# Shorter first normalisation groups, sums moved into the combining, weights' lower halves moved ahead, and at most four row sends under way

## What was changed

`NEXT` starts with two groups of two tiles in place of one of four, so the group numbers shift by one. The square roots of the first group move from ScalarE to GpSimd. `weights_lo` moves ahead of norm 0's differences, norm 1's rows are dealt to ScalarE and VectorE in another order, and `x + norm(x)` moves from GpSimd's four passes beside norm 1 to `add_norm` (VectorE, batches 0 to 3) and `combine` (GpSimd, the others). The ramp's instructions are reordered on all engines. A row send waits until the fourth one ahead of it has landed.

```diff
-    NEXT = ((0, 4), (4, 4), (8, 8), (16, 8), (24, 8))
+    NEXT = ((0, 2), (2, 2), (4, 4), (8, 8), (16, 8), (24, 8))
...
+        def landed(n):
+            return moe[0].rows[n % 4], 16 * (BT * len(range(n % 4, NBLK, 4)) + n // 4 + 1)
...
-                for g in range(NG):
-                    pool.wait_ge(l.hi, NG + g + 1)
-                    pool.tensor_tensor(group(xres, g), group(xres, g), group(xn, g), ALU.add).then_inc(l.added, 1)
...
             def combine(f):
+                link(pool.tensor_tensor(two(xres, f), two(xres, f), two(xn, f), ALU.add))
                 pool.wait_ge(moe[0].ygath[f % 4], 64 * (f // 4 + 1))
...
+                        n = TOPK * t + k
+                        if n >= 4:
+                            pool.wait_ge(*landed(n - 4))
                         pool.indirect_dma_start(
...
             moe_rows()
-            for f in range(4):
-                if f == 2:
-                    pool.wait_ge(moe[0].ygath[1], 64)
-                fetch_y(f)
+            fetch_y(0)
+            fetch_y(1)
+            next_root(0)
             pool.memset(negmax, 0.0).then_inc(Att.zeroed, 1)
+            pool.wait_ge(moe[0].ygath[1], 64)
+            fetch_y(2)
+            next_root(1)
+            fetch_y(3)
             pool.wait_ge(moe[0].last, 2)
             fetch_y(4)
-            next_root(1)
+            next_root(2)
             pool.wait_ge(moe[0].y, 2 + NBLK + NS)
-            for g in range(2, len(NEXT)):
+            for g in range(3, len(NEXT)):
...
# TensorE, attn_start
-                project(body1, 1)
                 for s in range(16):
                     score(0, 0, s, 0)
                     score(0, 0, s, 1)
-                    if s in (4, 6, 8):
-                        stack(body1, ("Q0", "Q1", "K0")[s // 2 - 2], 1)
+                    if s == 1:
+                        next_turn(1)
+                    if s == 3:
+                        project(body1, 1)
+                    if s in (6, 8, 10):
+                        stack(body1, ("Q0", "Q1", "K0")[s // 2 - 3], 1)
...
# VectorE, norm
-                norm_rows(0)
-                norm_rows(2)
-                for g in range(NG):
-                    lo(g)
+                half = GT // 2
+                norm_rows(range(GT)).then_inc(l.norm, 1)
+                if r == 0:
+                    norm_rows(range(2 * GT, 3 * GT)).then_inc(l.norm, 1)
+                    weights_lo()
+                    for g in range(NG):
+                        lo(g)
+                else:
+                    norm_rows(range(GT, GT + half))
+                    lo(0)
+                    norm_rows(range(GT + half, 2 * GT)).then_inc(l.norm, 1)
+                    norm_rows(range(3 * GT, 3 * GT + half))
+                    lo(1)
+                    lo(2)
+                    norm_rows(range(3 * GT + half, T)).then_inc(l.norm, 1)
+                    lo(3)
...
+            def add_norm(h):
+                ts = slice(2 * CB * h, 2 * CB * (h + 1))
+                dve.wait_ge(moe[0].y, 2 + moe[0].ahead)
+                dve.tensor_tensor(xres[:, ts, :], xres[:, ts, :], xn[:, ts, :], ALU.add).then_inc(Ln.added, 1)
...
             def next_first():
                 next_stats(0)
                 next_var(0)
-                next_rstd(0)
+                shared_result(0, NS - 3)
+                shared_result(0, NS - 2)
                 next_rows(0)
+                next_lo(0)
+                combine_gathered(1)
                 shared_result(0, NS - 1)
-                next_lo(0)
+                next_stats(1)
+                next_var(1)
...
                     if b in (0, 4, 8) and s % 2 == 0:
-                        next_tile(b // GB + 2, s // 2)
+                        next_tile(b // GB + 3, s // 2)
...
             def attn_start(body, body1):
                 qk_lo(body, 0)
-                for f in (2, 3):
-                    combine_gathered(f)
-                next_stats(1)
-                next_var(1)
-                qk_lo(body1, 1)
                 next_rows(1)
+                combine_gathered(2)
                 for s in range(16):
                     maximum(0, s)
-                    if s == 2:
+                    if s == 0:
                         next_lo(1)
+                    if s == 5:
+                        qk_lo(body1, 1)
+                    if s == 6:
+                        combine_gathered(3)
+                    if s == 8:
+                        next_stats(2)
+                        next_var(2)
+                    if s == 12:
+                        next_rows(2)
+                    if s == 14:
+                        next_lo(2)
```

More of the change, by code:

```diff
@@ L306, in build @@
             var = sem("n_var")
-            std = sem("n_std")
             rstd = sem("n_rstd")
@@ L337, in build @@
             padded = sem("p_padded")
-            sent = sem("p_sent")
             load = [sem(f"p_load{v}") for v in range(4)]
@@ L370, in __init__ @@
                     self.rows_out = sem("m0_rows_out")
-                    self.gath = [sem(f"m0_gath{u}") for u in range(4)]
+                    self.rows = [sem(f"m0_rows{u}") for u in range(4)]
                     self.ygath = [sem(f"m0_ygath{u}") for u in range(4)]
@@ L501, in attention @@
                 kinds = names(b, output, ahead, project, project)
-                group = b // GB + 2 if b % GB == 1 and b < LAST - 2 else None
+                group = b // GB + 3 if b % GB == 1 and b < LAST - 2 else None
                 split = sum(t <= CB * (b + 2) for t, _ in NEXT)
@@ L622, in load_blocks @@
                 sp.wait_ge(Post.padded, 16 * (E + 1))
-                sp.wait_ge(Post.sent, 16 * TOPK * T)
+                for n in range(TOPK * T - 4, TOPK * T):
+                    sp.wait_ge(*landed(n))
                 def fetch(n, v, row):
@@ L747, in moe_rows @@
             def moe_rows():
-                m, l = moe[0], Ln
-                for g in range(NG):
-                    pool.wait_ge(l.hi, NG + g + 1)
-                    pool.tensor_tensor(group(xres, g), group(xres, g), group(xn, g), ALU.add).then_inc(l.added, 1)
+                m = moe[0]
                 for u in range(4):
@@ L766, in fetch_rows @@
                                                 bass.IndirectOffsetOnAxis(ap=tok_i[:, n:n + 1], axis=0))\
-                            .then_inc(m.gath[f % 4], 16)
+                            .then_inc(m.rows[f % 4], 16)
                 pool.wait_ge(m.rows_out, 16 * NG)
@@ L863, in post_send @@
                     for k in range(TOPK):
+                        n = TOPK * t + k
+                        if n >= 4:
+                            pool.wait_ge(*landed(n - 4))
                         pool.indirect_dma_start(
                             region_dram, bass.IndirectOffsetOnAxis(ap=slot_i[:, k, t:t + 1], axis=0),
-                            hl[:, t, :], None).then_inc(Post.sent, 16)
+                            hl[:, t, :], None).then_inc(moe[0].rows[n % 4], 16)
             def send_results():
@@ L880, in _ @@
             moe_rows()
-            for f in range(4):
-                if f == 2:
-                    pool.wait_ge(moe[0].ygath[1], 64)
-                fetch_y(f)
+            fetch_y(0)
+            fetch_y(1)
+            next_root(0)
             pool.memset(negmax, 0.0).then_inc(Att.zeroed, 1)
+            pool.wait_ge(moe[0].ygath[1], 64)
+            fetch_y(2)
+            next_root(1)
+            fetch_y(3)
             pool.wait_ge(moe[0].last, 2)
             fetch_y(4)
-            next_root(1)
+            next_root(2)
             pool.wait_ge(moe[0].y, 2 + NBLK + NS)
-            for g in range(2, len(NEXT)):
+            for g in range(3, len(NEXT)):
                 first = NEXT[g][0] // CB
                 for f in range(first, first + GB):
-                    if f == first and g > 2:
+                    if f == first and g > 3:
                         pool.wait_ge(Next.combined, f - 7)
@@ L903, in _ @@
                 next_rows(g)
-                if g == 3:
+                if g == 4:
                     post_rows(0)
@@ L1102, in turn @@
                     if r == 0:
-                        pe.wait_ge(m.gath[u], 16 * BT * (i + 1))
+                        pe.wait_ge(m.rows[u], 16 * BT * (i + 1))
                     else:
@@ L1199, in moe_blocks, with next_turn @@
                         up_shared(n + 2)
[L1201 to L1209, removed]
+            def next_turn(b):
+                pe.wait_ge(Next.lo, b + 1)
+                for c in range(CB):
+                    for h in range(2):
+                        o = c * 2 * P + h * P
+                        last = pe.transpose(TB[b][:, o:o + P], hl[:, 2 * b + c, h * D:(h + 1) * D], ident16[:, :])
+                last.then_inc(Next.turned, 1)
             def attn_fill(body, name):
@@ L1437, in _ @@
             moe_blocks(0)
-            next_turns()
+            next_turn(0)
             pe.wait_ge(slots_made, 1)
```

(80 more changed lines are left out.)

## The program it belongs to

```python
x = x + attn_a(layernorm(x))     # "mix": Q * mean(K * V), rows of Q and K normalised
x = x + ffn(layernorm(x))        # first mixture of experts
x = x + attn_b(layernorm(x))     # softmax attention, 16 heads of 8, over 256 rows of a batch
x = x + ffn(layernorm(x))        # second mixture of experts

def ffn(x):                      # 8 experts, the two likeliest of a token
    p = softmax(x @ gate_w + gate_b)
    values, indices = top_k(p, 2)
    return x + mlp_shared(x) + sum(weight[k] * mlp[indices[k]](x) for k in range(2))
```

## Baseline

| what | before |
|---|---|
| median of 3 runs (lowest to highest) | 800.58 us (795.21 to 800.62) |
| the profiled execution, its span | 798.38 us, 796.6 us |
| busy share PE, PEld, DVE, ACT, POOL | 83%, 60%, 78%, 67%, 60% |
| chain that ended last, by engine | PE 53%, DVE 27%, ACT 10%, issue 5%, POOL 2% |
| GpSimd gathers of results (L779) | x64, 965 ns mean |
| GpSimd row sends (L864) | x64, 988 ns mean |
| granted clock 84 to 106 us, 300 to 317 us | 0.50, 0.55 |
| VectorE busy in 300 to 317, 317 to 334 us | 15.13, 15.65 us of 17 |

### One profiled run, no edit

How to read it: one execution, slowest core, us unless ns; L and a number is a source line. 1 busy time by engine, 2 the same in 40 slices (tenths; PEclk the granted TensorE clock), 3 DMA queues, 4 the chain that set the end, 5 groups by cost and what they waited for, 6 DMA issues and landing times.

```text
span 796.6 us, 22801 instructions
## 1 busy us (share of the span) xinstructions
PE 663.1 (83%) x7807; PEld 477.5 (60%) x7808; DVE 624.3 (78%) x1404; ACT 535.3 (67%) x1288; POOL 479.5 (60%) x504
## 2 busy tenths in 40 slices
PE   0566398999999967998899889889979899999991
PEld 0333388888989952333343444443448779898891
DVE  6599988677777458999988999999855367787838
ACT  4667758667666553888877888878864566666640
POOL 4998410777875278577077726027777637777730
PEclk9999589999999975999997999999988989999996
DMA  6232210233336111011001100000112222222236
GB/s 209 61 99 33 69 40 1 64 86 89 87 85 79 45 48 34 11 28 28 2 2 27 29 2 2 2 2 23 50 54 79 90 68 76 90 80 87 70 113 211
DMA packets 52521, 46.88 MB, mean 59 GB/s; under 512 B 8787, under 2 KB 44795, under 8 KB 52456
## 3 DMA queue, kind: packets, MB, share of 16 engines
q1 hardware_dynamic: 43368, 28.02, 12.2%
q0 software_dynamic: 9088, 17.98, 8.4%
HBM read 26.76 MB, written 20.13 MB: 59 GB/s over the span
## 4 chain that ended last, share of the span: by engine, by line
PE 53%; DVE 27%; ACT 10%; issue 5%; POOL 2%; DMA 1%; SPq 1%; DVEq 0%; ACTq 0%; POOLq 0%
PE ps L926 26%; PE ps L1070 13%; DVE mx L2393 10%; PE ps L1085 4%; PE ps L1327 4%; PE ps L1110 2%; POOL rows L864 2%; DVE xres L2267 2%; ACT xn L1460 2%; ACT scratch L1678 1%; PE ps L1340 1%; DVE hlo L2386 1%; DVE hhi L2380 1%; DVE stats L1780 1%; DVE rnorm L1834 1%
## 5 line engine op out<-in xcount | busy, mean ns | idle before, releaser
L1547 ACT ACTIVATE h<-ps,b1T 128x256 f32<-128x256 f32 x440 | 172.1, 479 | 49.4 <-PE ps L926 45.8
L2393 DVE TENSOR_REDUCE mx<-ps 128x2 f32<-128x512 f32 x256 | 171.1, 683 | 16.7 <-PE ps L926 15.7
L1678 ACT ACTIVATE scratch<-ps 128x512 f32<-128x512 f32 x256 | 152.5, 614 | 36.4 <-PE ps L926 35.0
L926 PE MATMUL ps<-xg,w1s 128*128 128x256 f16 x936 | 117.0, 276 | 11.7 <-issue 9.3
L765 POOL DMA_INDIRECT scratch<-rows,tok_i x78 | 90.4, 1159 | 58.8 <-DVE tok_i L2171 35.3
L1070 PE MATMUL ps<-w2s,hhi 128*128 x1248 | 117.2, 219 | 0.0
L875 POOL DMA_INDIRECT ytok<-yst,didx x78 | 89.3, 1144 | 43.5 <-DVE yst L2201 22.8
L926 PE MATMUL ps<-kst,qst 32*128 32x256 f16 x512 | 98.6, 287 | 16.3 <-DVE mx L2393 13.4
L926 PEld LDWEIGHTS ps<-xg,w1s 128*128 x936 | 88.0, 99 | 25.8 <-issue 15.9
L1573 ACT ACTIVATE xg<-ps 128x512 f16<-128x512 f16 x78 | 46.6, 598 | 78.9 <-PE ps L1110 78.7
L2141 DVE SCALAR_TENSOR_TENSOR hlo<-h,hhi 128x1024 f16<-128x1024 f32 x78 | 95.6, 1225 | 2.7
(11 more groups left out here) (318 smaller groups left out, 1364.9 us busy)
## 6 DMA issues: line engine op xcount, KB each, us to landing
gy<-rows SPq DMA_DIRECT2D x39, 136.0 KB, 2.2
ysorted<-yst SPq DMA_DIRECT2D x39, 128.0 KB, 1.8
h<-in_L_ffn_ew SPq DMA_DIRECT2D x16, 256.0 KB, 3.0
scratch<-ytok SPq DMA_DIRECT2D x16, 256.0 KB, 3.3
xres<-in_L_attn_a_x SPq DMA_DIRECT2D x4, 512.0 KB, 5.5
rows<-hl SPq DMA_DIRECT2D x4, 512.0 KB, 3.1
out_x<-xres SPq DMA_DIRECT2D x3, 512.0 KB, 4.7
scratch<-rows,tok_i POOLq DMA_INDIRECT x78, 3.1
```

Source lines behind the costliest of these rows:

```text
L926: return pe.matmul(o, a, b, start=start, stop=stop)
L1547: last = act.activation(h32[:, u % 2, f], HB[u % 2][:, f], ACT.Gelu_apprx_tanh, bias=b1T[:, ds(e * CH + c, 1)], scale=1.0 / PS)
L1678: act.activation(prb[:, (s // 4 * 4 + (s + 2) % 4) % 8, :], ps[:, s % 2, :], ACT.Exp, scale=HD ** -0.5 / (PS * PS))\
L2393: dve.tensor_reduce(mx[:, c, j:j + 5:4], ps[:, 2 + s % 2, :].rearrange("p (n k) -> p n k", n=2), AX_X, ALU.max).then_inc(Att.mx, 1)
```

## Timing with the edit

New time over old: 1.0062, so slower.

The changed kernel took 803.80 us (median of 27 runs, 799.11 to 809.76) against 798.73 us for the kernel before (27 runs, 794.52 to 804.91): ratio 1.0062, 95% interval 1.0042 to 1.0082, slower by 5.0 us. The profiled execution has a span of 798.9 us, 2.3 us above that of before; its PE is busy for 83%, DVE 78%, ACT 66%, POOL 60%.

The account below looks back on a forecast made before the run. VectorE, GpSimd and their hand-overs were taken to set the end around the changed places, with TensorE waiting. Terms: -4.4 - 1.2 + 7 = +1.4 us, less about 2 us for VectorE free of GpSimd's adds: 800 us, range 788 to 806.

Parts of the forecast that it names:

- a gain of 5.6 us in the two norms: Start and second norm: 4.4 us from the weights' lower halves and 1.2 us from norm 1.
- 2 us more for VectorE running free of GpSimd's sums: VectorE work running free of GpSimd's adds: about 2 us less time.
- the square root ahead of batch 5's gathers comes at about 305 us of the old clock, and GpSimd's third combined batch at 332: Ramp: third root, behind nine maxima, at about 305 us (old root 299.09); third batch combined at 332 us, before 323.2.
- body 0 ends 7 us later on the old clock: Attention body 0: VectorE waits in order for the third combined batch, ending about 7 us later; the ramp's gain is gone.
- 4.4 us from the weights' lower halves: Start: lower halves move into an idle stretch of VectorE; of TensorE's 4.91 us idle, 4.4 us are taken back.
- 1.2 us from norm 1: Second norm: GpSimd's four adds leave and rows are cut finer; TensorE's 0.6 us steps go on pacing, so only 1.2 us.
- the first scores come about 7 us earlier by the ramp alone: Ramp: with two tiles normalised ahead, the first turn skips its 4.57 us wait; first scores some 7 us earlier.
- the send limit is free on the sends: Row sends: the limit of four should cost nothing; one lands in 2.26 us, four take GpSimd over 4 us to issue.
- The strongest other side: Third root near 299 us, combinings keep ahead: ramp gives 5 to 7 us, norms 5.6; 788 us, chance 0.27 (over 1% faster).

Follow-up runs that it names:

- the norm parts alone: Kernel before plus weights' lower halves ahead of norm 0's differences and norm 1's rows dealt anew; GpSimd's sums stay beside norm 1: 803.03 us, ratio 1.0034.

## Looking back

### Why the prediction was wrong

The forecast was 800 us, 0.6 us under the 800.58 us then known, from a gain of 5.6 us in the two norms, a loss of 7 us in ramp and body 0, and 2 us more for VectorE running free of GpSimd's sums. Measured: 0.6% or 5.0 us slower. The step that failed is the last of these terms: the 2 us turned a sum of +1.4 us, slower, into -0.6 us, faster, and the traces have nothing for them that was not counted already. The loss from GpSimd's late batches was forecast as a mechanism and came, but at 9.5 us and not 7. At the last statistics of body 0 the terms were -3.5, -1.3 and +9.5 us, in sum +4.7 us, where the forecast had -4.4, -1.2, +7 and -2.

**The main cause of the outcome** is that GpSimd is late in attention body 0. In both kernels GpSimd gathers batch 5 only behind a square root that needs a variance of VectorE. The change puts that variance behind nine maxima of the scores, so these gathers begin at 302.25 us (before: 300.34), while VectorE's first maximum of the scores is 13.0 us earlier. GpSimd idles for 6.1 us, then needs 8.4 us per combined batch, and VectorE stands still three times, for 2.1, 4.9 and 3.7 us. With the gathers of batches 5 to 7 left out none of these statistics waits for GpSimd and the kernel took 792.8 us, 0.9% under the kernel before; with only batch 5's four gathers moved ahead of that root it took 798.3 us, 0.2% under it (interval 0.5% under to level), against 0.6% over it for the change. With GpSimd's sums of batches 4 to 7 left out it took 802.0 us, 0.2% over it: the sums are the lesser part.

**Right: the square root ahead of batch 5's gathers comes at about 305 us of the old clock, and GpSimd's third combined batch at 332.** The old clock is the time of the changed kernel plus the 4.8 us by which it was early at the last shared blocks. The root began at 301.03 us, 305.8 on the old clock. The third batch was combined at 326.97 + 0.72 = 327.7 us, on the old clock 332.5.

**Right in kind, too small: body 0 ends 7 us later on the old clock.** It was 9.5 us: +4.7 us at its last statistics, plus the 4.8 us of lead that went in. The forecast read the delay where VectorE waits for the third combined batch, where it was 7.5 us (327.72 + 4.8 - 325.00), and took the rest of the body to be as fast as before. But the rest took 7.6 us (327.72 to 335.30) instead of 5.6 (325.00 to 330.61). In that stretch VectorE waited for TensorE's scores twice, 1.05 us in all, and not at all before the change; from the start of two small operations on the maxima, right behind the wait, to the next maximum it was 1.5 us instead of 0.8. The granted clock from 317 to 334 us was 0.60 instead of 0.85, from 334 to 351 us 0.80 instead of 1.00; how much of the 2 us is the clock's no run isolates.

**Too large: 4.4 us from the weights' lower halves, made earlier ahead of the mix.** They did take TensorE's idle time ahead of the mix from 4.91 to 0.61 us, and the mix started 4.6 us earlier. At norm 1 only 3.5 us were left of it in the changed kernel, and 1.8 to 4.3 us in the five other kernels that have this part. TensorE's granted clock from 60 to 84 us was 0.80 in the changed kernel and 0.99 before, but it does not order the kernels: one at 0.93 kept 2.7 us, one at 0.89 kept 4.3. Why part of the lead is lost stays open.

**Right: 1.2 us from norm 1, with its rows dealt anew and the sums gone.** From its standard deviation to the first shared result it took 25.3 us instead of 26.6.

**Wrong: about 2 us more for VectorE free of GpSimd's sums.** The kernel before ran these sums from 89.82 to 103.08 us, in its timeline of GpSimd:

```profile
89.82 13.26 POOL L752 TENSOR_TENSOR xres<-xres,xn 128x1024 f32<-128x1024 f32 x4 [11.35 <-ACT hl L1469]
```

The first shared result came at 111.23 us. So what the sums cost VectorE lies inside norm 1 and is in those 1.3 us already; from the first shared result to that of batch 14 both kernels took 171.2 us. The term was counted twice. In sum the parts outside ramp and limit were priced at 7.6 us; with all of them, the old ramp and no limit the kernel took 1.0002 (0.9973 to 1.0032) times the time before, so at most 2.2 us faster. The new ramp and the limit on the row sends then make up the difference between 1.0002 and 1.0062, some 5 us, with an uncertainty of about 3 us.

**Right: the first scores come about 7 us earlier by the ramp alone.** It was 8.2 us (13.0 less the 4.8 of the lead). **Right: the send limit is free on the sends.** Four sends take 5 us to issue and one lands in 2.3 us, and the sends kept their pace of 1.26 us. From the last send to TensorE's first turn of a routed block it took 5.2 us (633.95 to 639.11), and 5.1 before (632.35 to 637.49). No run leaves the limit out alone; with it in place and only batch 5's gathers moved, the kernel took no longer than before.

**The strongest other side**, 788 us if GpSimd keeps ahead, had the right condition and too good a price: with the gathers of batches 5 to 7 left out it was 792.8 us.

**Norm 1's rows and GpSimd's sums.** With the norm rows dealt anew and the sums left beside them, the kernel took 1.0034 times the time before. Four of VectorE's rows that began within a sum of 3.38 us took 3.15 us and ended 0.94 us behind it; without a sum they took 1.06 us. This fits a rule of the Trainium skill, page "SBUF — State Buffer", section "Who interferes with whom": a VectorE instruction with two inputs in SBUF and a GpSimd instruction that reads SBUF share a read port, which is an exclusive lock, so that the one that issues first makes the other wait. The trace agrees. From norm 1's standard deviation to the first shared result it took 26.6 us before, 31.7 with the rows dealt anew and the sums beside them, and 25.3 with the sums gone; and the sums, once moved, land in the combining that is late in body 0.

### What to carry to other kernels

When a stage is brought forward, write down for every engine what it is waited for at the next hand-over, and place its in-order list by those times: here one wait that moved behind nine maxima held four gathers that needed nothing of it, and moving them ahead was worth 6.7 us. Read the slack of the helper engine before giving it work: in the kernel before, GpSimd's third combined batch was only 1.8 us ahead of its use, and 0.8 us per batch already uses that up. A wait in the middle of a full pipeline can cost more than its own length: here the delay at the wait was 7.5 us, and 9.5 us at the end of the body.

### What the runs showed of the hardware that was not expected

GpSimd's sums and VectorE's norm work took turns instead of slowing each other evenly. With the norm parts alone, the lower half on VectorE ran from 87.01 to 88.23 us; the sum of 128x1024 that GpSimd began at 87.06 ended at 90.44, 2.2 us behind that lower half, and a GpSimd difference of the same size, with VectorE at other work, took 2.13 us in the attention bodies of the kernel before. VectorE's four rows, next in order at 88.23 us, ended at 91.38, 0.94 us behind the sum. The 1.17 us from GpSimd's start to the end of the lower half plus 2.13 us are 3.3 us, close to the sum's 3.38: each seems to have waited for the other in full. In all, from 92.50 to 100.15 us VectorE did two lower halves and four rows, work of 3.4 us in the changed kernel.

What comes behind body 0 took 466.0 us before (330.61 to 796.6) and 463.1 to 470.3 us in six other single executions, with dips of the granted clock in different attention bodies (0.83 from 432 to 451 us before, 0.99 from 436 to 453 us after). A difference of 2 us between two single profiles says nothing by itself; the changed kernel's profile showed +2.3 us of span where the timed runs gave +5.0.
